# Pairwise field products on one core: six middle fields meet the eight early fields first, the rest of their pairs alternate with the second pass of five fields

**Profiler page.** How to read it: one execution, slowest core, us unless ns; L and a number is a source line. 1 busy time by engine, 2 the same in 40 slices (tenths; PEclk the granted TensorE clock), 3 DMA queues, 4 the chain that set the end, 5 groups by cost and what they waited for, 6 DMA issues and landing times.

```text
span 816.4 us, 9195 instructions
## 1 busy us (share of the span) xinstructions
PE 767.4 (94%) x3312; PEld 625.2 (77%) x3312; DVE 681.9 (84%) x582; ACT 150.9 (18%) x389; POOL 245.3 (30%) x364
## 2 busy tenths in 40 slices
PE   4999999999999998998999989999899999999991
PEld 2888888888888886777787868777678888888880
DVE  1899999999999977986888869797889999989981
ACT  3332222112222112120112121111211121221200
POOL 5553333133333132231313131231312331331300
PEclk9999999999999999999899999999999999999996
DMA  8999999999999999999999999999989999999997
GB/s 344 385 428 421 425 431 425 433 425 427 426 430 427 426 430 426 428 428 427 408 423 423 418 414 417 414 409 414 376 334 413 428 428 427 428 426 424 428 430 309
DMA packets 38492, 338.50 MB, mean 415 GB/s; under 512 B 4272, under 2 KB 4272, under 8 KB 14128
## 3 DMA queue, kind: packets, MB, share of 16 engines
q1 hardware_dynamic: 25920, 298.59, 86.8%
q10 hardware_dynamic: 12528, 39.33, 12.2%
HBM read 48.50 MB, written 289.41 MB: 414 GB/s over the span
## 4 chain that ended last, share of the span: by engine, by line
PE 64%; DMA 24%; DVE 7%; issue 2%; SPq 0%; POOL 0%; ACT 0%; DVEq 0%; ACTq 0%
DMA out_dram<-pages 23%; PE prod_ps L277 22%; PE prod_ps L278 21%; PE prod_ps L279 21%; DVE pages L374 6%; DMA pages<-x_dram 1%; DVE x_lo L349 1%; DVE pages L379 0%; SPq L198 0%; POOL x_lo L241 0%; ACT x_hi L318 0%; SPq L188 0%; DVEq L151 0%; POOL w_lo L233 0%; SPq L192 0%
## 5 line engine op out<-in xcount | busy, mean ns | idle before, releaser
L374 DVE TENSOR_TENSOR pages<-prod_ps,pages 128x1024 f32<-128x1024 f32 x550 | 647.4, 1216 | 87.1 <-DMA out_dram<-pages 60.9
L277 PE MATMUL prod_ps<-x_hi,w_hi 128*128 128x512 f32 x1104 | 436.2, 395 | 31.1 <-DVE pages L374 14.6
L278 PE MATMUL prod_ps<-x_lo,w_hi 128*128 128x512 f32 x1104 | 433.7, 393 | 0.0
L279 PE MATMUL prod_ps<-x_hi,w_lo 128*128 128x512 f32 x1104 | 433.1, 392 | 0.0
L233 POOL TENSOR_TENSOR w_lo<-w_sb,w_hi 128x128 fp32r<-128x128 f32 x276 | 130.4, 473 | 511.8 <-ACT w_hi L305 509.2
L277 PEld LDWEIGHTS prod_ps<-x_hi,w_hi 128*128 128x128 f32 x1104 | 209.3, 190 | 86.3 <-issue 24.3
L279 PEld LDWEIGHTS prod_ps<-x_hi,w_lo 128*128 128x128 f32 x1104 | 209.6, 190 | 44.4
L278 PEld LDWEIGHTS prod_ps<-x_lo,w_hi 128*128 128x128 f32 x1104 | 209.6, 190 | 42.1
L305 ACT CAST w_hi<-w_sb 128x128 fp32r<-128x128 f32 x276 | 82.2, 299 | 609.4 <-PE prod_ps L279 604.7
L241 POOL TENSOR_TENSOR x_lo<-pages,x_hi 128x512 fp32r<-128x512 f32 x84 | 116.0, 1383 | 28.4 <-ACT x_hi L318 23.9
L318 ACT CAST x_hi<-pages 128x512 fp32r<-128x512 f32 x112 | 69.3, 622 | 24.3 <-PE prod_ps L279 10.8
## 6 DMA issues: line engine op xcount, KB each, us to landing
out_dram<-pages SPq DMA_DIRECT2D x113, 2048.0 KB, 17.9
out_dram<-pages SPq DMA_DIRECT2D x49, 1024.0 KB, 14.0
pages<-x_dram ACTq DMA_DIRECT2D x21, 1024.0 KB, 12.4
w_sb<-w_dram ACTq DMA_DIRECT2D x66, 256.0 KB, 10.2
pages<-x_dram SPq DMA_DIRECT2D x7, 1024.0 KB, 14.4
pages<-x_dram SPq DMA_DIRECT2D x4, 256.0 KB, 4.0
out_dram<-pages SPq DMA_DIRECT2D x4, 256.0 KB, 15.7
w_sb<-w_dram SPq DMA_DIRECT2D x3, 256.0 KB, 8.9
```

What stands on the lines that cost most here:

```text
L277: nc.tensor.matmul(prods[:, cols(b)], hi[:], x_hi[g % X_SLOTS][:], start=True, stop=False)
L278: nc.tensor.matmul(prods[:, cols(b)], hi[:], x_lo[g % X_SLOTS][:], start=False, stop=False)
L279: nc.tensor.matmul(prods[:, cols(b)], lo[:], x_hi[g % X_SLOTS][:], start=False, stop=True).then_inc(prod_ready, 1)
L374: nc.vector.tensor_tensor(page[k][:, half], prod_ps[q % 2][:, half], src[:, half], ALU.mult).then_inc(piece_done, 1)
```

**Old kernel.**

| what | before |
|---|---|
| median of three runs | 816.7 us |
| the profiled execution, its own time | 818.21 us |
| its span in the profile | 816.4 us |
| TensorE matmuls, busy | 767.4 us (94%), 3,312 matmuls |
| VectorE, busy | 681.9 us (84%) |
| ScalarE, GpSimd, busy | 150.9 us (18%), 245.3 us (30%) |
| moved by DMA | 338.50 MB, mean 415 GB/s |
| DMA rate in the first two of 40 slices | 344 and 385 GB/s |
| DMA rate in the middle of the span | 425 to 433 GB/s in most slices |
| the chain that ended last | PE 64%, DMA 24%, DVE 7% |

**Computes.**

```python
# r_x: (2048, 24, 128) f32, W: (276, 128, 128) f32
pairs = np.array(list(itertools.combinations(range(24), 2)))   # 276 pairs i < j
pi, pj = pairs[:, 0], pairs[:, 1]
xi, xj = x[:, pi, :], x[:, pj, :]
return jnp.einsum('bpe,pef->bpf', xi, W) * xj
```

**Modification.** The early group grows from seven fields to eight (16 to 23), so the middle group is fields 5 to 15. Its upper five fields (15 to 11) go on as before: the early fields, then the higher middle ones. Its lower six (10 to 5) meet the early eight alone, in rows of eight pairs, after which the early fields' pages come free. Their pairs with higher middle fields follow as six further rows of 5 to 10 pairs, taken in turn with the five rows (11 pairs each) of the fields loaded twice. The rows are now 34 instead of 28. A field used in two rows without a second load keeps its page. At the start, field 21 is loaded ahead of field 23, each weight chunk ahead of the field beside it, and the early look-ahead is 28 pairs instead of 21.

```diff
-EARLY = 7
+EARLY = 8
+
+LATE = 6
...
-X_AHEAD_EARLY = 21
+X_AHEAD_EARLY = 28
...
-        rows += [(i, list(early) + list(range(i + 1, fields - EARLY)), 1) for i in reversed(between)]
-        rows += [(i, list(between), 2) for i in reversed(twice)]
+        rows += [(i, list(early) + list(between)[i + 1 - TWICE:], 1) for i in reversed(between[LATE:])]
+        rows += [(i, list(early), 1) for i in reversed(between[:LATE])]
+        second = [(i, list(between)[i + 1 - TWICE:], 1) for i in reversed(between[:LATE])]
+        again = [(i, list(between), 2) for i in reversed(twice)]
+        for r in range(max(LATE, TWICE)):
+            rows += second[r:r + 1] + again[r:r + 1]
...
-        loads[0] += [(fields - 2, 1), (fields - 1, 1)]
-        for r, (i, _, nth) in enumerate(rows[1:], 1):
+        loads[0] += [(fields - 2, 1), (fields - 3, 1), (fields - 1, 1)]
+        known = set(loads[0])
+        for r, (i, _, nth) in enumerate(rows):
             ahead = X_AHEAD_EARLY if r < EARLY - 1 + TWICE else X_AHEAD
-            loads[max(0, self.first[r] - ahead)].append((i, nth))
+            if (i, nth) not in known:
+                loads[max(0, self.first[r] - ahead)].append((i, nth))
+                known.add((i, nth))
...
             for c, (f, nth) in enumerate(plan.loads[0][1:], 1):
-                load_x(f, nth)
                 if c < W_SLOTS:
                     load_w(c)
+                load_x(f, nth)
```

**Predicted.** The prediction took transfers to bound the kernel, TensorE close behind; 6 us won from lost stretches, 0 to 2 us charged at the start, and an unsized smaller end backlog led to 809 us, between 802 and 818.

**Effect.** New time over old: 1.0016, so close to no change.

The changed kernel takes 818.4 us (median of 20 runs, 817.53 to 819.25), the kernel before, measured beside it, 817.1 us (20 runs, 815.99 to 818.77). The ratio is 1.0016, 95% interval 1.0009 to 1.0022: slower by about 1.3 us, where 8 us less had been forecast, and just outside the forecast range.

A forecast was written before the change was run, and what follows sets the result against it.

The forecast's parts named there:

- The other 25 us are stretches below that rate: Whole kernel: all bytes at 428 GB/s take 791 us; the other 25 us are spent in stretches below that rate.
- the crowding: From 400 to 510 us field pages crowd out free ones; claimed loss about 2.8 us, similar just behind.
- Half of 12 us: Lost stretches of the crowded middle: shorter crowding wins back half of the 12 us, 6 us.
- 0 to 2 us for the start: Kernel start: a charge of 0 to 2 us, as the first product waits for a later field.
- TensorE may set the pace there, with a smaller backlog: Last 100 pairs: TensorE, at 2.7 us a pair, may set the pace; smaller end backlog instead of the 26 us tail.
- The rival for slower: Six loads in 48 crowded pairs: ScalarE's in-order page wait holds back weights, dip doubles to 14 us, 823 us; slower 0.17.

**Why the prediction was wrong.**

**The main cause.** The end of this kernel is set by one of its 16 DMA engines, which takes longer than the rest for the same packets (628 ns on the mean for 16 KB, where 93% of all take 611 ns), and the change gives it no fewer bytes. In the last 7 us of the changed kernel it works alone: 20 to 33 GB/s, about a sixteenth of the 428 GB/s that all 16 move. Worked out from the last of the 16 completions of each transfer, times 16, its pace from 100 to 790 us is 417 GB/s before and 416 GB/s after the change. It does not fall with the mean rate: from 400 to 640 us, where the mean over all engines goes down from 427 and 428 to 405 and 404 GB/s, it is 418 and 411 GB/s (a transfer of 1 or 2 MB is the grain of these figures, which makes several GB/s). 337.9 MB of data at 416 GB/s are 812 us; by the rates of the first 10 us (9 and 194 GB/s in the first two stretches of 2 us) about 4 us are lost there, an estimate, and together that is the span of 816 to 817 us. No bytes were removed, so no time was. Where bytes are removed, time goes: with the six loads of fields 10 to 5 cut to a quarter, 4.7 MB less, the kernel took 805.65 us, 12.7 us less than the changed kernel (11.3 us at that pace).

**"The other 25 us are stretches below that rate": the step that failed.** The forecast took the mean rate of 16 engines as the yardstick, and each stretch below 428 GB/s as time that could be won back. Most of it was not lost: 791 us at 428 GB/s become 812 us at the pace of the slow engine. In the dip, the stretch of low rate, 15 engines run out of work: a page comes free when its store has landed on all 16 engines, and the last completion is there 7 us behind the last but one, in both kernels. VectorE then waits for pages, for 13.1 us between 460 and 512 us of the changed kernel:
```profile
DVE pages L384 <- DMA out_dram<-pages: 13.1, 11, 2.4
```
While TensorE and the 15 wait, the slow engine works on, and the lag falls to 2 us behind the dip. In the kernel before its packets follow each other without a gap through the dip at 590 to 612 us, while each of the other 15 stands idle for 2 to 5 us near 606 us. A dip is the moment at which the others are made to wait; where it stands and how wide the crowding is made no difference here. The change cut the pairs with 17 or more field pages from 43 to 26 and the 1 MB stores from 49 to 31, and the stretch from 400 to 640 us went from 405 to 404 GB/s. With the rows of fields 10 to 5 made whole again and the rest of the change kept, which brings back 43 such pairs, the kernel took 817.27 us, against 818.4 us with the whole change.

**"Half of 12 us" and "0 to 2 us for the start".** The sum's own terms, 6 us won and 0 to 2 us paid, make 811 to 813 us; the rest down to 809 us hung on a smaller backlog at the end, for which the forecast gave no figure. The half was a share without a row behind it, and the measured gain is nothing. The start was better than forecast: 425 instead of 386 GB/s from 20 to 41 us, about 2 us by the mean rate. It brought nothing: in that same kernel, which has the new start, it left 817.27 us, beside 817.07 us for the kernel before. Where this gain goes is open. By the completions the slow engine of the changed kernel is now ahead of that of the kernel before (0.5 MB at 100 us, 1.2 MB at 400 us), now behind it (0.7 MB at 300 us, 0.6 MB at 640 us), which is within the grain of a transfer.

**"TensorE may set the pace there, with a smaller backlog."** TensorE was busy for 150 of 150 us from 640 us on, but it does not set the end. The time from the last product to the end of the span did shrink, from 17.0 to 14.9 us, but the last product came 2.9 us later. With the five second loads (fields 4 to 0) cut to a quarter of their bytes, all behind the dip, the kernel took 809.3 us, 9.1 us less than the changed kernel; 3.9 MB at 416 GB/s are 9.4 us. And without a third of the matmuls, but with the number of TensorE instructions kept, it took 817.6 us.

**The rival for slower** had six loads in 48 crowded pairs double the dip because ScalarE waits in order for a page. The dip did move there, with 402 and 380 GB/s, but it did not grow as a whole, and with those waits shortened from 17 to under 1 us the kernel took 818.2 us, no less.

**What makes that engine slow** stays open. It was suspected of carrying TensorE's instruction fetches as well. The number of instructions does count: with the third of a product's three matmuls left out, which is 2,208 TensorE instructions and nine fetches of 16 KB less, the kernel took 813.6 us, and with as many waits put in their place 817.6 us. But the fetches are not on that engine: none of the six after 655 us in the changed kernel, and none of the eight after 583 us in the kernel before, is among its packets. What changes is the time of its data packets, 626.1 against 629.7 ns for 16 KB, which is about the 4 us. Why is not shown, nor which of the 16 engines it is: the trace does not name the engine of a packet.

The trace shows 16 completions for each transfer, up to 14 us apart. The Trainium skill, page "DMA: Bandwidth & Descriptors", section "Why a DMA increments its semaphore by 16 and not by 1", says that the engines of one transfer finish independently and each posts its own count; the trace agrees. The same page of the Trainium skill, section "Latency and other measured facts", says that engines 7 and 15 are usually slower in traces and guesses at the descriptor rings of transfers that GpSimd issues as the cause. Here SyncE and ScalarE issue every transfer of data, and one engine lags all the same, so that guess does not explain this kernel.

**What to carry to other kernels.**

Where transfers bound a kernel like this one, the bound is the slowest of the engines that share them, and the mean rate hides it: look at the last microseconds, where one sixteenth of the full rate running on alone gives it away, and at how far apart the completions of one transfer lie. A dip of the mean rate is worth its area only if the slow engine stands still in it. Fewer bytes shortened this kernel by their time at the slow engine's pace, and fewer TensorE instructions shortened it too; a better order of the same bytes did not. And a run that answers as a theory says does not yet show the theory's mechanism: the runs with fewer instructions did, and the packets showed another one.

**What the runs showed of the hardware.**

- One DMA engine of 16 took 628 ns on the mean for a packet of 16 KB where the others took 611 ns (changed kernel, 640 to 790 us). In the dip it was 7 us behind the others on the mean, up to 12.3 us for a single transfer, and it ended 7.0 us after them.
- An instruction fetch of 16 KB for TensorE takes about 0.93 us as a packet, on other engines than the slow one. 2,208 TensorE instructions fewer, nine fetches, were worth 4.0 us of 817.6.
- A third less TensorE matmul time (766 to 641 us busy), with 2,208 waits of 51 ns in its place and the same bytes, left the time where it was: 817.6 us.
